# Start-up loads in order of need, later bias columns from staged pieces, and column sums and norm ends in another order

**Trace summary.** The page is one execution under the profiler, slowest core; times in us unless marked ns, Lnnn a source line. Parts: engine busy times, 40 slices in busy tenths (PEclk is TensorE's granted clock), DMA queues, the critical chain, the costliest instruction groups (busy, mean ns, idle before and its releaser), DMA issues.

```text
span 1825.9 us, 35130 instructions
## 1 busy us (share of the span) xinstructions
PE 1644.1 (90%) x10748; PEld 1190.4 (65%) x10748; DVE 1525.0 (84%) x4605; ACT 1276.7 (70%) x2753; POOL 926.3 (51%) x650
## 2 busy tenths in 40 slices
PE   3698989999999999999999998998948999999985
PEld 3466666767767776776776665665636777767763
DVE  4488998899888889888889898888868888888872
ACT  2588877877777777777777786776726667677664
POOL 1346655654455554445565664675534445445432
PEclk9799999999999999999999999999979999999997
DMA  8301000010000000000000000000000011010001
GB/s 286 98 24 36 17 23 11 6 35 0 0 0 0 0 0 0 0 0 0 27 29 25 13 24 24 13 24 26 27 6 1 18 36 33 21 36 18 30 24 35
DMA packets 49871, 46.85 MB, mean 26 GB/s; under 512 B 2432, under 2 KB 48176, under 8 KB 49776
## 3 DMA queue, kind: packets, MB, share of 16 engines
q1 hardware_dynamic: 48656, 42.92, 7.6%
q0 software_dynamic: 400, 1.97, 0.3%
q10 hardware_dynamic: 720, 0.81, 0.1%
HBM read 37.29 MB, written 8.39 MB: 25 GB/s over the span
## 4 chain that ended last, share of the span: by engine, by line
PE 53%; DVE 17%; ACT 15%; issue 9%; POOL 4%; DVEq 1%; DMA 1%; ACTq 0%; POOLq 0%
PE bank L981 18%; PE bank L994 16%; DVE junk L1306 4%; PE bank L1088 3%; PE bank L1054 3%; ACT bank L729 3%; ACT gt L727 2%; DVE z L1350 2%; PE bank L1044 2%; DVE gt L1375 2%; PE bank L969 2%; POOL xin L614 2%; PE bank L1064 2%; PE bank L949 2%; ACT z L712 1%
## 5 line engine op out<-in xcount | busy, mean ns | idle before, releaser
L994 PE MATMUL bank<-w2h,gt 128*128 (+1 forms) x3072 | 568.5, 274 | 2.7 <-DVE b1c L1289 2.7
L981 PE MATMUL bank<-ht,w1h 128*128 128x512 f16 x1536 | 463.2, 384 | 63.3 <-DVE gt L1375 62.5
L727 ACT ACTIVATE gt<-bank,b1c 128x512 f16<-128x512 f32 x384 | 262.8, 684 | 263.9 <-PE bank L981 262.9
L994 PE MATMUL bank<-w2l,gt 128*128 (+1 forms) x1536 | 420.2, 274 | 0.0
L1375 DVE TENSOR_TENSOR gt<-bank,gt 128x512 f16<-128x512 f32 x384 | 259.3, 685 | 99.7 <-ACT bank L729 99.5
L994 PEld LDWEIGHTS bank<-w2h,gt 128*128 128x128 f16 x3072 | 301.8, 98 | 58.4 <-DVE b1c L1289 3.1
L479 POOL TENSOR_TENSOR rstd<-ve,half 128x4 f32<-128x4 f32 x96 | 98.0, 1020 | 461.6 <-DVE ve L1340 378.7
L981 PE MATMUL bank<-ht,w1l 128*128 128x512 f16 x768 | 294.1, 383 | 0.0
L981 PEld LDWEIGHTS bank<-ht,w1h 128*128 (+1 forms) x1536 | 147.1, 98 | 177.0 <-issue 39.8
L729 ACT ACTIVATE bank<-bank,b1c 128x512 f32<-128x512 f32 x384 | 251.6, 655 | 0.0
L994 PEld LDWEIGHTS bank<-w2l,gt 128*128 128x128 f16 x1536 | 150.9, 98 | 43.5 <-issue 0.3
(11 more groups left out here) (203 smaller groups left out, 3390.2 us busy)
## 6 DMA issues: line engine op xcount, KB each, us to landing
xs<-in_x SPq DMA_DIRECT2D x16, 512.0 KB, 4.6
xin<-in_x SPq DMA_DIRECT2D x16, 512.0 KB, 3.7
out<-xin SPq DMA_DIRECT2D x16, 512.0 KB, 3.2
adji<-in_adj SPq DMA_DIRECT2D x28, 256.0 KB, 3.7
xin<-in_L_gnn_W SPq DMA_DIRECT2D x8, 512.0 KB, 3.8
gt<-in_L_gnn_W SPq DMA_DIRECT2D x2, 1024.0 KB, 17.8
z<-in_adj SPq DMA_DIRECT2D x4, 256.0 KB, 8.0
hb<-in_L_gnn_W SPq DMA_DIRECT2D x1, 1024.0 KB, 9.2
```

Of the source, the lines that this page charges most:

```text
L727: eng.activation(gt[:, 0, m, :], hid[HID[m]][:, :], ACT.Gelu, scale=1.0 / WS, bias=b1c[:, l, m:m + 1]).then_inc(gh_done, 1)
L981: ins = eng.matmul(hid[HID[m]][:, :], w[:, l, k, m * 128:(m + 1) * 128], ht[own][:, a, k, :], start=(n == 0), stop=(n == 3 * KD - 1))
L994: ins = eng.matmul(pair(ff, g), gt[:, a, k, g * N:(g + 1) * N], w[:, l, k, :], start=(k == 0 and a == 0 and w is w2h and g % 2 == 0), stop ...
```

**Starting point.**

| | before |
|---|---|
| median of 3 runs | 1830.48 us |
| profiled execution, its own time | 1827.79 us |
| span of its trace | 1825.9 us |
| PE busy | 1644.1 us (90%) |
| DVE busy | 1525.0 us (84%) |
| ACT busy | 1276.7 us (70%) |
| POOL busy | 926.3 us (51%) |
| mean granted TensorE clock | 0.969 of full speed |
| moved by DMA | 46.85 MB |

**Task.**

```python
# x: (64, 128, 256) f32, adj: (64, 128, 128) int32
for l in range(3):                                  # first network
    si = x @ attn_w[l, :d]; sj = x @ attn_w[l, d:]  # column sums
    scores = si[:, :, None] + sj[:, None, :] + attn_b[l]
    scores = where(scores >= 0, scores, 0.2 * scores)
    attn = softmax(where(adj or eye, scores, -inf), axis=-1)
    h = layernorm(x + attn @ x, g1[l], beta1[l])
    ff = gelu(h @ W1[l] + b1[l]) @ W2[l] + b2[l]    # W1: 256 x 1024, W2: 1024 x 256
    x = layernorm(h + ff, g2[l], beta2[l])
x = _layernorm(x0 + x)
x = _layernorm(x + attention_with_top16_of_each_row(x, adj, W, a))
x = _layernorm(x + x + x @ (sum of weights) + bias_of_labels_summed(adj))
x = _layernorm(x + attention_of_projected_features(x, adj, W, b, attn))
```

**Modification.**

- Loads: the first adjacency, W1 of layer 0, the second features and adjacency come before W2 of layer 0; the third features come before the late pieces; W1 of layer 2 is no longer loaded into `hb`. The five broadcast gains and offsets are issued by GpSimd only once W1 of layer 0 has landed, and the attention columns of layers 1 and 2 apart from those of layer 0.
- Beginning on VectorE: mask and scores of group 0, then the columns of group 1, then the low halves; the low half of W2 moves into step -1.
- Bias columns of layers 1 and 2: `late_shift(p)` multiplies the piece in `late` with beta1 at the end of steps 0 to 3 and VectorE adds them in the next step, instead of `shift(1)` and `shift(2)` in steps -1 and 0. `gain1(0)` no longer waits for them.
- Every step: the column sums of group t+2, first in VectorE's step t before, become those of group t+3 and come in two halves between the last `gelu_low` of step t. The end of the second norm moves ahead of `gelu_low(t, 4)` in all steps. On GpSimd `gain2(t-1)` comes before `gain1(t+1)`. The transposes that spread the columns come one piece earlier, and so does `bend`.
- The steps -1 to 5 are written out, and the loop of two steps begins at 6 instead of 2.

```diff
...
@@ -368,18 +366,18 @@
             load_adj(0)
             eng.dma_start(stage[:, 0:2048].rearrange("p (k h) -> p k h", k=KD),
                           w1[0].rearrange("(k p) h -> p k h", p=128)).then_inc(w_in[0], 16)
-            eng.dma_start(stage[:, 2048:4096].rearrange("p (k d) -> p k d", k=KH),
-                          w2[0].rearrange("(k p) d -> p k d", p=128)).then_inc(w_in[1], 16)
             eng.wait_ge(x_in[0], 16)
             eng.sem_inc(x_ready, 1)
             load_x(1, 1)
             load_adj(1)
+            eng.dma_start(stage[:, 2048:4096].rearrange("p (k d) -> p k d", k=KH),
+                          w2[0].rearrange("(k p) d -> p k d", p=128)).then_inc(w_in[1], 16)
+            load_x(2, 0)
+            for g in range(2, NG_FIRST):
+                load_adj(g)
             for k in range(KD):
                 eng.dma_start(late[:, k, :], w1[1, 128 * k:128 * (k + 1), :]).then_inc(late_in[k], 16)
-            eng.dma_start(last_w1.rearrange("p (k h) -> p k h", k=KD),
-                          w1[2].rearrange("(k p) h -> p k h", p=128)).then_inc(last_in, 16)
             load_late_adj(NG_FIRST)
-            load_x(2, 0)
 
             for g in range(1, NG):
                 eng.wait_ge(x_in[g % 2], 16 * (g // 2 + 1))
@@ -390,11 +388,9 @@
             for g in range(NG_FIRST + 1, NG):
                 eng.wait_ge(late_edge_ready, 2 * (g - NG_FIRST) - 1)
                 load_late_adj(g)
-                piece = g - NG_FIRST + 1
-                if piece < PIECES:
+                piece = g - NG_FIRST
+                if 2 <= piece < PIECES:
                     eng.wait_ge(late_low, piece - 1)
-                    if piece == 2:
-                        eng.wait_ge(shift_ready, 2)
                     eng.dma_start(late[:, piece % 2, :] if piece < 2 * KD else
                                   late[:, piece % 2, :].rearrange("p (k d) -> p k d", d=D),
                                   piece_of(piece)).then_inc(late_in[piece % 2], 16)
@@ -463,13 +459,10 @@
             eng.wait_ge(const_ready, 2)
             eng.memset(one[:, :], 1.0).then_inc(one_ready, 1)
             eng.tensor_scalar(off_diag[:, :], ident[:, :], 1.0, FAR, ALU.subtract, ALU.mult).then_inc(init_chain, 1)
-            for tile, src in ((g1b, g1), (betab, beta1), (junk_b2, b2), (g2b, g2), (beta2b, beta2)):
-                eng.dma_start(tile[:, :, :] if tile is not junk_b2 else tile, src.partition_broadcast(128))\
-                   .then_inc(gain_in, 16)
-            eng.wait_ge(gain_in, 16 * 5)
-
-            eng.tensor_tensor(out=betab[:, :, :], in0=betab[:, :, :], in1=junk_b2, op=ALU.add)\
-               .then_inc(hb_chain, 1)
+            def gains():
+                eng.wait_ge(gain_in, 16 * 5)
+                eng.tensor_tensor(out=betab[:, :, :], in0=betab[:, :, :], in1=junk_b2, op=ALU.add)\
+                   .then_inc(hb_chain, 1)
 
             def wide(t, l):
                 return t[:, l, :].unsqueeze(1).to_broadcast([128, G, D])
@@ -481,7 +474,8 @@
             def gain1(s, l, own):
 
                 if isinstance(s, int) and s == 0:
-                    eng.wait_ge(shift_ready, L)
+                    gains()
+                    eng.wait_ge(hb_chain, 1)
                 eng.wait_ge(z_ready, s + 1)
                 wait(eng, ff_read, 2 * (s - 1))
                 eng.tensor_tensor(out=hb[:, own, :, :], in0=z[:, :, :], in1=wide(g1b, l), op=ALU.mult)\
@@ -555,17 +549,12 @@
                     enter(t - 2, own)
                 if there(t - 1):
                     root(var2_ready, rstd2_ready, ve2, rstd2, t - 1)
+                if there(t - 1):
+                    gain2(t - 1, layer(t - 1))
+                if there(t + 1):
+                    gain1(t + 1, layer(t + 1), 1 - own)
                 if ends:
-                    if there(t - 1):
-                        gain2(t - 1, layer(t - 1))
-                    if there(t + 1):
-                        gain1(t + 1, layer(t + 1), 1 - own)
                     root3(t - 2)
-                else:
-                    if there(t + 1):
-                        gain1(t + 1, layer(t + 1), 1 - own)
-                    if there(t - 1):
-                        gain2(t - 1, layer(t - 1))
 
             def constants():
                 eng.wait_ge(ff_ready, 2 * LAST)
@@ -623,12 +612,16 @@
                 add_pos(i - 1, y[1 - own], bsum, posb, bpos, y_raw)
                 outer_root(n2, i + 1)
 
+            eng.wait_ge(w_in[0], 16)
+            for tile, src in ((g1b, g1), (betab, beta1), (junk_b2, b2), (g2b, g2), (beta2b, beta2)):
+                eng.dma_start(tile[:, :, :] if tile is not junk_b2 else tile, src.partition_broadcast(128))\
+                   .then_inc(gain_in, 16)
             eng.wait_ge(init_chain, 2)
             mask_scores(0)
             step(-1, 1)
             step(0, 0)
             for t in range(1, NG - NG_FIRST + 2):
-                step(t, t % 2, masks=t <= NG - NG_FIRST, piece=t - 1 if t <= PIECES else None)
+                step(t, t % 2, masks=t <= NG - NG_FIRST, piece=t - 2 if 2 <= t < PIECES + 2 else None)
             two_by_two(eng, step, NG - NG_FIRST + 2, LAST + 2)
             for t in range(LAST + 2, STEPS):
                 step(t, t % 2, ends=True)
@@ -647,17 +640,21 @@
 
         @block.scalar
         def _(eng):
-            eng.dma_start(aw[:, :, :], attn_w.partition_broadcast(128)).then_inc(cols_in, 16)
+            eng.dma_start(aw[:, 0, :], attn_w[0].partition_broadcast(128)).then_inc(cols_in, 16)
             eng.dma_start(ab[:, :], attn_b.partition_broadcast(128)).then_inc(cols_in, 16)
             for tile, src in ((g1c, g1_down), (beta1c, beta1_down), (b1c, b1_down)):
                 eng.dma_start(tile[:, :, :], src).then_inc(cut_in, 16)
-
-            def first_high_halves():
+            eng.wait_ge(w_in[0], 16)
+            eng.dma_start(aw[:, 1:L, :], attn_w[1:L].partition_broadcast(128)).then_inc(more_cols_in, 16)
+
+            def first_up_halves():
                 eng.wait_ge(g1c_ready, 1)
                 eng.wait_ge(w_in[0], 16)
                 for k in range(KD):
                     eng.activation(w1h[:, 0, k, :], stage[:, H * k:H * (k + 1)], ACT.Copy,
                                    scale=g1c[:, 0, k:k + 1]).then_inc(w_used, 1)
+
+            def first_down_halves():
                 eng.wait_ge(w_in[1], 16)
                 eng.activation(w2h[:, 0, :, :].rearrange("p k h -> p (k h)"), stage[:, KD * H:2 * KD * H],
                                ACT.Copy, scale=WS).then_inc(w_used, 1)
@@ -666,8 +663,8 @@
 
                 high, _, scale = halves_of(p)
                 eng.wait_ge(late_in[p % 2], 16 * (p // 2 + 1))
-                if p < KD:
-                    eng.wait_ge(shift_ready, 2)
+                if p < 2 * KD:
+                    eng.wait_ge(shift_ready, p + 2)
                 eng.activation(late[:, p % 2, :], late[:, p % 2, :], ACT.Copy, scale=scale).then_inc(late_scaled, 1)
                 eng.wait_ge(late_scaled, p + 1)
                 eng.activation(high, late[:, p % 2, :], ACT.Copy).then_inc(late_high, 1)
...
@@ -875,8 +872,9 @@
                         norm3(t - 3)
                     if m == 1 and piece is not None:
                         late_high_half(piece)
+                    if m == 1:
+                        bend(t + 2)
                     if m == 2:
-                        bend(t + 2)
                         norm1(t + 1)
                     if m == 4:
                         heads(t + 1, 1 - own)
...
@@ -949,16 +948,24 @@
                         eng.matmul(pair(agg, g), pts[:, g, :], xs[:, slot_of(s), g, :], start=True, stop=True)\
                            .then_inc(agg_ready, 1)
 
-            def shift(l):
-
-                tile = (stage, late[:, :, :].rearrange("p k h -> p (k h)"), last_w1)[l]
+            def shift():
+
                 eng.wait_ge(cut_in, 16 * 3)
-                for ready in ((w_in[0],), late_in, (last_in,))[l]:
-                    eng.wait_ge(ready, 16)
+                eng.wait_ge(w_in[0], 16)
                 for m in range(KH):
                     for k in range(KD):
-                        ins = eng.matmul(ff[min(l, 1)][:, KH * l + m:KH * l + m + 1], tile[:, H * k + 128 * m:H * k + 128 * (m + 1)],
-                                         beta1c[:, l, k:k + 1], start=(k == 0), stop=(k == KD - 1))
+                        ins = eng.matmul(ff[0][:, m:m + 1], stage[:, H * k + 128 * m:H * k + 128 * (m + 1)],
+                                         beta1c[:, 0, k:k + 1], start=(k == 0), stop=(k == KD - 1))
+                ins.then_inc(shift_ready, 1)
+
+            def late_shift(p):
+
+                l, _, k = piece_place(p)
+                eng.wait_ge(late_in[p % 2], 16 * (p // 2 + 1))
+                eng.wait_ge(htl_done, KD * (p + 2))
+                for m in range(KH):
+                    ins = eng.matmul(agg[0][:, m:m + 1], late[:, k, 128 * m:128 * (m + 1)], beta1c[:, l, k:k + 1],
```

(127 more changed lines are left out.)

**Forecast.** Loads and waits were taken to bound the beginning, TensorE the loop; nothing large was to change in the last three networks. 1830.5 - 18 (beginning) - 12 (loop) = 1800 us, range 1783 to 1818 us.

**After the run.** The edit cost 10.4% of the run time.

| | before | after |
|---|---|---|
| median | 1829.18 us (4 runs, 1827.57 to 1835.59) | 2021.42 us (4 runs, 2019.96 to 2022.34) |
| ratio to before | | 1.1043, 95% interval 1.1015 to 1.1071 |
| profiled execution, its own time | 1827.79 us | 2020.89 us, span 2019.0 us |
| PE busy | 1644.1 us (90%) | 1707.0 us (85%) |
| DVE busy | 1525.0 us (84%) | 1718.5 us (85%) |

The account below looks back on a forecast made before the run.

Parts of the forecast that it names:

- The beginning: Start of the kernel, where a chain of loads and waits sets the pace: 18 us saved, perhaps 25.
- The wait of 13.8 us: VectorE's stand until 69.1 us for GpSimd's `hb` of group 0: it goes, counted as 12 us saved.
- the other loads: Other inputs of the group, expected to bind a little later once the 13.8 us wait goes; 12 us counted.
- The four late shifts: Late shifts in dense steps: four take 7.5 us, less the part replacing work in old steps; counted minus 4 us.
- The loop: Repeated steps: half of VectorE's 26.6 us of `gelu_low` waits in 900 us given back, 12 us saved.
- The limit: In the loop: TensorE, busy 582.6 of 600 us, so VectorE's new order can give back only its waits.
- the 3.4 us, 1.7 us a half: Column sums' time in each step; their halves were to delay the fifth and sixth `gelu_low` by 1.7 us each.
- The way to the other side: Strongest way to a slower kernel, in some 45 steps: 50 us lost against 18 won, 1860 us; slower given 0.06.
- the delayed fifth `gelu_low`: In the steps, behind a half of the column sums: could hold TensorE about 0.6 us in some 45 steps.
- the later `hb`: GpSimd's `hb` after `gain2`, 4.8 us later: could hold TensorE about 0.6 us in some 45 steps.

**Why the prediction was wrong.**

**Main cause, measured.** The change put VectorE's column sums, which read two tensors from on-chip memory, at the time at which GpSimd applies its gains and offsets (four operations of 2.4 us), and there VectorE's operation waits out GpSimd's: a sum of 128x256 took 1356 ns instead of 454 ns. With the sums replaced by statistics operations of the same length with a single on-chip input, in the same places and with GpSimd's work complete, they took 414 ns and the kernel fell from 2021.4 to 1759.2 us. With the real sums put back at the head of the step, and nothing else, it took 1854.2 us. The Trainium skill, page "SBUF — State Buffer", section "Who interferes with whom", states this rule: a VectorE instruction with two SBUF inputs contends with a GpSimd instruction that reads SBUF. The same page, section "Summary: rules for kernel authors", adds that the second one to issue is blocked until the first ends. The traces agree: each of the four sums that stood beside GpSimd in a middle step ended 0.3 us after one of GpSimd's operations. The section on who interferes with whom says that `tensor_scalar` in its two-port mode contends as well; here the second norm's end, a `tensor_scalar`, took 942 ns on average beside `gain1` and 407 ns without it, though the profile does not name the mode it ran in.

The longer VectorE work did not only leave TensorE idle. From the first `gain1` to the last TensorE was busy 70 us longer than with the old order of the steps, for the same matmuls, while its granted clock was 0.93 instead of 0.99, and idle 137 us longer. VectorE waited 86 us of the 900 us in the loop for TensorE's banks, so part of this slower TensorE work may have stood in its way; that was not separated.

**The beginning, forecast 18 us saved: right.** With the new beginning alone the kernel took 1807.4 us, 21 us under the 1828.1 us of the kernel before beside it. The wait of 13.8 us for GpSimd's first output went, as was said, and the other loads did not eat it up. The four late shifts were counted with minus 4 us. They were not measured by themselves. From the third `gain1` to the seventh, where three of the four stand, that kernel took 113.7 us (84.63 to 198.29 us) and the kernel before 109.4 us (109.16 to 218.55 us); what else differs in these steps was not separated.

**The loop, forecast 12 us saved: wrong, 214 us lost** (2021.4 - 1807.4 us). The limit was named rightly: TensorE was busy 97% of the loop, and VectorE's order could give back only 26.6 us of waits. The step that failed is the price of the moved work. The prediction took the column sums along to their new place at the 3.4 us, 1.7 us a half, that they had at the head of the step, where GpSimd stands idle. In a middle step the four sums of the first half took 9.1 us there (1.32 + 2.60 + 2.56 + 2.58 us), and over 900 us a sum took 1356 ns instead of 454 ns. The prediction did not ask what GpSimd does at the new place. The answer was in the trace before: a norm's end of four pieces took 4.14 us from 798.30 us on beside `gain1` (796.94 to 801.97 us):

```profile
796.94 2.35 POOL L487 TENSOR_TENSOR hb<-z,g1b 128x1024 f32<-128x1024 f32 x1
...
799.45 2.52 POOL L490 TENSOR_TENSOR hb<-hb,betab 128x1024 f32<-128x1024 f32 x1 [0.16 <-POOL hb L487]
...
798.30 4.14 DVE L1428 TENSOR_SCALAR z<-z,mv,rstd 128x256 f32<-128x256 f32 x4
```

In the first 20 us of that trace a single column sum stood beside a GpSimd operation, and it was five times as long as its neighbours:

```profile
16.65 0.42 DVE L1306 SCALAR_TENSOR_TENSOR junk<-xs,aw 128x256 f32<-128x256 f32 x1
16.83 1.90 POOL L471 TENSOR_TENSOR betab<-betab,ht 128x768 f32<-128x768 f32 x1 [11.46 <-DMA beta2b<-in_L_gnn_beta]
...
17.00 2.02 DVE L1306 SCALAR_TENSOR_TENSOR junk<-xs,aw 128x256 f32<-128x256 f32 x1
...
18.95 0.41 DVE L1306 SCALAR_TENSOR_TENSOR junk<-xs,aw 128x256 f32<-128x256 f32 x1
```

With that price the sum would have come out on the right side. An estimate from these rows: four GpSimd operations of 2.4 us in the way of four sums are some 9.6 - 4 x 0.42 = 8 us more on VectorE, less 2.1 us that the norm's end saves, so 6 us a step in which VectorE had 1.8 us to spare (66.0 us of waits for ScalarE in about 36 steps): some 4 us a step, 200 us in 48 steps. The row of these waits, in the kernel before from 260 to 1160 us:

```profile
DVE gt L1375 <- ACT bank L729: 66.0, 100, 1.2
```

Measured over 18 middle steps were 30.0 instead of 24.7 us, 5.3 us a step, so the estimate comes near the 214 us in part by luck: by the means VectorE had 5.1 us more work a step, and the idle time that the estimate uses up did not shrink, since waits for TensorE's banks took the place of those for ScalarE. In the early steps GpSimd also splits weights and makes masks, and the step took 34.3 us (149.29 - 114.97 us, from one mask addition to the next) instead of 27.3 us.

**The way to the other side** was given as 1860 us, from the delayed fifth `gelu_low` and the later `hb`, 0.6 us each per step. Neither mechanism is the one. With equally long work without collisions in the same places TensorE waited for `gelu_low` only 3.5 us in 900 us, and GpSimd's order stayed changed. That kernel, which leaves the scores' column terms out, was even 48 us faster than the new beginning with the old order. How much of this comes from the place in VectorE's queue is not shown: its norm's end is free of the collision too (408 instead of 922 ns a piece).

**GpSimd's order** matters only by what it collides with. In the changed kernel, `gain1` put first again gave 1994.1 us: the collision moved from the sums (837 ns) to the norm's end (1164 ns). With the sums back at the head of the step, `gain2` first gave 1854.2 us and `gain1` first 1811.5 us. With `gain2` first the later `gain1` reached into the head of the step and held the first sum for 1.7 us, and TensorE waited 62.2 instead of 31.2 us for VectorE in 900 us. How 1.7 us a step become 43 us in all was not taken apart further.

**Left open.** No kernel kept the real sums in the new place without a collision, so what the new place would be worth with them is known only from the replaced ones. Nor did a run separate the second on-chip input of the sums from their 256 written columns and their accumulator. The kernel with the replaced sums and the one with `gain1` alone put first again ran once each; their distances to the changed kernel, 262 and 27 us, are well above the spread of its four runs, 2.4 us.

**What to carry to other kernels.**

Before an operation of VectorE is moved, look up in GpSimd's timeline what runs at the new place, and price the operation by a row in which it stood beside the same kind of neighbour, not by its mean: here operations with two on-chip inputs and the in-place `tensor_scalar` waited a GpSimd operation out, and those with one input in PSUM did not. An operation whose mean lies well above that of others of its shape was here the mark of such a collision, and it could be seen before the change: the norm's end took 942 ns, other operations on 128x256 took 424 to 477 ns. When engine orders are changed together, ask also where the partner's work ends up: with the sums at the head of the step GpSimd's order alone made 43 us of difference. And ask which wait of the limiting engine a collision feeds: the faster of these two kernels was the one in which VectorE was busier.

**What the runs showed of the hardware beyond what was expected.**

- Beside GpSimd's `tensor_tensor` operations of 2.4 us a VectorE `scalar_tensor_tensor` of 128x256 with two on-chip inputs took up to 2.60 us in the step shown, and one got through per GpSimd operation; undisturbed it took 0.41 us. GpSimd's gain and offset operations went only from 2.35 to 2.54 us at that place.
- The statistics operation (one on-chip input, 414 ns) was not disturbed, nor were the operations with one input in PSUM: `gelu_low` took 683 to 687 ns on average in all kernels.
- `tensor_scalar` on 128x256 f32, one tensor input, took 407 ns alone, and 922 to 1164 ns on average in the kernels in which it stood beside GpSimd's `gain1`.
- With TensorE busy 519.6 instead of 582.6 of 600 us in the loop, its mean granted clock there was 0.93 instead of 0.99 of full speed. In the changed kernel's stretch from 60 to 80 us, where it was busy throughout, the granted clock was 1.00, the upper of its two levels, against 0.72 on average before, where it was busy half the time.
